# The front of an attention and mixture-of-experts kernel: paired loads, padded similarities, two guesses, reordered search and flag

**Profile.** How to read it: one execution, slowest core, us unless ns; L and a number is a source line. 1 busy time by engine, 2 the same in 40 slices (tenths; PEclk the granted TensorE clock), 3 DMA queues, 4 the chain that set the end, 5 groups by cost and what they waited for, 6 DMA issues and landing times.

```text
span 205.4 us, 3386 instructions
## 1 busy us (share of the span) xinstructions
PE 162.4 (79%) x1139; PEld 153.6 (75%) x1139; DVE 145.0 (71%) x405; ACT 111.3 (54%) x243; POOL 92.9 (45%) x146
## 2 busy tenths in 40 slices
PE   7993000489841979999999999999999999999910
PEld 7552000479840959999999999999999999999900
DVE  2248879767898829958958949949949949946300
ACT  2148589921652017757757847747657667554000
POOL 3066656003370573000881871862863854506370
PEclk9955555558995599999999999999999999999975
DMA  3999000001125126919539639549559420402240
GB/s 75 303 368 359 15 3 0 0 5 48 62 98 209 51 71 175 306 44 320 113 72 356 125 78 378 84 143 333 75 171 322 49 59 8 46 0 26 29 52 0
DMA packets 18419, 25.82 MB, mean 126 GB/s; under 512 B 6816, under 2 KB 12448, under 8 KB 18400
## 3 DMA queue, kind: packets, MB, share of 16 engines
q1 hardware_dynamic: 14544, 20.53, 29.8%
q0 software_dynamic: 3856, 5.06, 14.8%
HBM read 21.35 MB, written 4.49 MB: 126 GB/s over the span
## 4 chain that ended last, share of the span: by engine, by line
PE 69%; DVE 13%; POOL 5%; issue 5%; ACT 3%; DMA 2%; POOLq 0%; DVEq 0%; ACTq 0%
PE ps L540 16%; PE ps L499 11%; PE ps L505 11%; PE ps L500 11%; PE ps L383 3%; PE ps L373 2%; PE ps L489 2%; PE ps L550 2%; ACT att L639 2%; PE ps L411 2%; DMA xg<-xn_rows,gather_ids 2%; PE ps L562 2%; PE ps L414 2%; POOL out L1222 2%; PE ps L376 1%
## 5 line engine op out<-in xcount | busy, mean ns | idle before, releaser
L1222 POOL DMA_INDIRECT out<-y,scatter_ids x24 | 40.1, 1673 | 57.4 <-DVE y L1036 52.8
L499 PE MATMUL ps<-xt_hi,w_hi 128*128 128x288 f32 (+1 forms) x176 | 50.3, 301 | 0.2 <-DVE att L1006 0.2
L500 PE MATMUL ps<-xt_hi,w_lo 128*128 128x288 f32 (+1 forms) x176 | 49.3, 295 | 0.0
L289 DVE TENSOR_TENSOR w_lo<-raw,w_hi 128x688 fp32r<-128x688 f32 (+2 forms) x48 | 39.9, 851 | 0.2
L505 PE MATMUL ps<-xt_lo,w_hi 128*128 128x288 f32 (+1 forms) x176 | 38.0, 297 | 0.0
L1212 POOL DMA_INDIRECT xg<-xn_rows,gather_ids x24 | 27.0, 1125 | 14.2 <-DVE gather_ids L984 7.1
L499 PEld LDWEIGHTS ps<-xt_hi,w_hi 128*128 128x128 f32 (+1 forms) x176 | 32.6, 185 | 0.6 <-DVE att L1006 0.4
L500 PEld LDWEIGHTS ps<-xt_hi,w_lo 128*128 128x128 f32 (+1 forms) x176 | 32.8, 187 | 0.0
L709 ACT CAST w_hi<-raw 128x688 fp32r<-128x688 f32 (+1 forms) x42 | 32.5, 791 | 0.2
L505 PEld LDWEIGHTS ps<-xt_lo,w_hi 128*128 128x128 f32 (+1 forms) x176 | 28.0, 186 | 0.2 <-DVE xt_lo L998 0.2
L540 PE MATMUL ps<-h_hi,w_hi 128*128 128x288 f32 (+1 forms) x84 | 25.2, 304 | 0.0
(11 more groups left out here) (155 smaller groups left out, 288.8 us busy)
## 6 DMA issues: line engine op xcount, KB each, us to landing
raw<-in_down SPq DMA_DIRECT2D x8, 640.0 KB
raw<-in_gate SPq DMA_DIRECT2D x8, 624.0 KB
raw<-in_up SPq DMA_DIRECT2D x8, 624.0 KB
xn_rows<-xn SPq DMA_DIRECT2D x2, 528.0 KB, 3.0
xs<-in_x SPq DMA_DIRECT2D x1, 1024.0 KB, 6.1
raw<-in_down_rest SPq DMA_DIRECT2D x16, 48.0 KB
raw<-in_gate SPq DMA_DIRECT2D x8, 64.0 KB
raw<-in_up SPq DMA_DIRECT2D x8, 64.0 KB
```

The lines of the kernel that those rows point to most:

```text
L289: return ns.tensor_tensor(w_lo[slot][:, c0:c1], raw[slot][:, c0:c1], w_hi[slot][:, c0:c1].bitcast(F32), ALU.subtract)
L499: nc.tensor.matmul(out, w_hi[s][:, c:c + width], xt_hi[:, k, :], start=(k == 0), stop=False)
L500: nc.tensor.matmul(out, w_lo[s][:, c:c + width], xt_hi[:, k, :], start=False, stop=False)
L1222: pool.indirect_dma_start(out=out_rows, in_=y[e % 2][t][:], in_offset=None, out_offset=bass.IndirectOffsetOnAxis(ap=scatter_ids[0:rows, c: ...
```

**Timings so far.**

| what | before |
|---|---|
| median of three runs | 206.72 us |
| the profiled execution, its own time | 207.05 us |
| span from its first to its last instruction | 205.4 us |
| mean granted TensorE clock | 0.865 |
| TensorE, VectorE, ScalarE, GpSimd busy | 162.4, 145.0, 111.3, 92.9 us |
| the last final guess | 30.29 us into the span |
| the first mask | 41.78 us |
| the first symmetrising matmul | 42.72 us |
| token lists gathered, first expert's transposes | about 74.7 us |

**Reference program.**

```python
# x: 4 x 256 x 256, ctx: 4 x 256 x 64; the change acts on the first block only
sim = einsum('bhnd,bhmd->bnm', ctx @ Wq.T, ctx @ Wk.T) / 32        # heads summed: one 256x256 map per batch
k = int(256 * 0.3)                                                 # 76
threshold = top_k(sim, k)[..., -1:]                                # the 76th largest of every row
A = sigmoid(sim) * (sim >= threshold)
A = (A + swapaxes(A, -1, -2)) * 0.5
x = x + (1 - g) * layernorm(x) + g * A                             # g = sigmoid(gamma)
# second block: layernorm, router (8 experts, best 2), gate/up/silu/down of each expert, weighted sum
x = x + moe(layernorm(x))
```

**Change tried.** The loads of Wq and of the first half of the context go to ScalarE's queue, and each half of the context has its own semaphore. The context and M are padded with zeros to 128 rows, so that projections and similarities contract over 128. The statistics and the Sign passes read the similarities in PSUM; the copy to SBUF, which the search still needs, comes before the last Sign pass of a batch. There are two corrections of a guess and not three, with another first guess and a density for each step. The statistics of x move from ahead of the search to between the searches of batches 1 and 2. VectorE issues the masks of batches 0 and 1 before it reads the flag, into x2 so that they can be done again; TensorE gets more filler products. The choice of the threshold takes three broadcast instructions instead of eight small ones.

```diff
-STEPS_OF_GUESS = 3
-GUESS_DENSITY = 130.0
+STEPS_OF_GUESS = 2
+GUESS_AT = 0.58
+GUESS_DENSITY = (120.0, 170.0)
...
-        passes = [(0, 0), (0, 1), (1, 0), (0, 2), (1, 1), (1, 2), (2, 0), (3, 0), (2, 1), (3, 1), (2, 2), (3, 2)]
+        passes = [(0, 0), (0, 1), (1, 0), (2, 0), (1, 1), (3, 0), (2, 1), (3, 1)]
...
-            sp.dma_start(wq_sb[:], wq).then_inc(ctx_loaded, 16)
-            sp.dma_start(wk_sb[:], wk).then_inc(ctx_loaded, 16)
-            sp.dma_start(ctx_sb[:], ctxT).then_inc(ctx_loaded, 16)
+            sp.dma_start(wk_sb[:], wk).then_inc(qk_loaded, 16)
+            sp.dma_start(ctx_sb[0:D, TOK // 2:TOK], ctxT[:, TOK // 2:TOK]).then_inc(ctx_loaded[1], 16)
...
-                nc.tensor.matmul(ps[0:D, PROJ[b], 0:N], m_sb[:], ctx_sb[:, b * N:(b + 1) * N],
+                pe.wait_ge(ctx_loaded[b // BPG], 16)
+                nc.tensor.matmul(ps[:, PROJ[b], 0:N], m_sb[:], ctx_sb[:, b * N:(b + 1) * N],
...
-            keep_clock_up(11, IDS)
-            pe.wait_ge(ctx_loaded, 48)
+            keep_clock_up(4, IDS)
+            pe.wait_ge(qk_loaded, 32)
...
             project(0)
-            for b in range(B):
-                if b < B - 1:
-                    project(b + 1)
-                similarities(b)
+            project(1)
+            project(2)
+            similarities(0)
+            project(3)
+            similarities(1)
+            similarities(2)
+            similarities(3)
...
+            pe.wait_ge(searched, 1)
+            keep_clock_up(11, XNT[0])
             pe.wait_ge(missed_ready, 1)
...
-                    nc.tensor.matmul(ps[:, SIM[b], r * N:(r + 1) * N], ident[:], att[:, b * TPB + r, :],
+                    nc.tensor.matmul(ps[:, SIM[b], r * N:(r + 1) * N], ident[:], x2[:, b * TPB + r, :],
...
-            keep_clock_up(6, XNT[0])
+            keep_clock_up(10, XNT[0])
...
-            copy_sim(0)
-            copy_sim(1)
-            for at, (b, i) in enumerate(passes):
-                if at in (1, 2):
-                    copy_sim(at + 1)
-                act.wait_ge(guess_ready[b], i + 1)
+            act.dma_start(wq_sb[:], wq).then_inc(qk_loaded, 16)
+            act.dma_start(ctx_sb[0:D, 0:TOK // 2], ctxT[:, 0:TOK // 2]).then_inc(ctx_loaded[0], 16)
+            for b, i in passes:
+                if i == STEPS_OF_GUESS - 1:
+                    copy_sim(b)
+                act.wait_ge(guess_ready[b], TPB * (i + 1))
                 for r in range(TPB):
                     j = b * TPB + r
-                    nc.scalar.activation(att[:, j, :], sim[:, j, :], ACT.Sign, scale=-1.0, bias=guess[:, j:j + 1],
+                    nc.scalar.activation(att[:, j, :], ps[:, SIM[b], r * N:(r + 1) * N], ACT.Sign, scale=-1.0, bias=guess[:, j:j + 1],
                                          accum_out=signs[:, j:j + 1]).then_inc(signs_counted, 1)
...
+            nc.vector.memset(m_sb[:], 0.0).then_inc(padded, 1)
+            nc.vector.memset(ctx_sb[D:P, :], 0.0).then_inc(padded, 1)
...
-                dve.wait_ge(sim_copied, b + 1)
+                dve.wait_ge(sim_done, TPB * (b + 1))
                 for r in range(TPB):
-                    nc.vector.bn_stats(stats_sim[:, b * TPB + r, :], sim[:, b * TPB + r, :]).then_inc(dve_step, 1)
+                    nc.vector.bn_stats(stats_sim[:, b * TPB + r, :], ps[:, SIM[b], r * N:(r + 1) * N]).then_inc(dve_step, 1)
...
-                for j in range(NT):
-                    nc.vector.scalar_tensor_tensor(chosen[:, j, :], iota_lo[:, 0:WINDOW], wanted[:, j:j + 1],
-                                                   top[:, j, :], ALU.is_equal, ALU.mult,
-                                                   accum_out=threshold[:, j:j + 1]).then_inc(dve_step, 1)
+                step(nc.vector.tensor_tensor(chosen[:], iota_lo[:, None, 0:WINDOW].to_broadcast(bc),
+                                             wanted[:, :, None].to_broadcast(bc), ALU.is_equal))
+                step(nc.vector.tensor_tensor(chosen[:], chosen[:], top[:], ALU.mult))
+                step(nc.vector.tensor_reduce(threshold[:], chosen[:], AX.X, ALU.add))
...
-            for b in range(B):
-                find_threshold(b)
+            find_threshold(0)
+            find_threshold(1)
+            x_statistics()
+            find_threshold(2)
+            nc.vector.sem_inc(searched, 1)
+            find_threshold(3)
...
+            for b in range(BPG):
+                mask(b, dve_step)
+            steps[0] += BPG * TPB
             dve.wait_ge(missed_seen, 1)
             missed_rows = dve.value_load(missed_any[0:1, 0:1], min_val=0, max_val=1)
             with dve.If(missed_rows > 0):
                 thresholds_in_general()
-            for b in range(B):
-                mask(b)
+                for b in range(BPG):
+                    mask(b, general_step)
+                dve.wait_ge(general_step, (2 * ROUNDS + 1) * NT + 1 + BPG * TPB)
+            dve.wait_ge(dve_step, steps[0])
+            nc.vector.sem_inc(att_ready, BPG * TPB)
+            for b in range(BPG, B):
+                mask(b, att_ready)
...
+            def guess_slopes(b):
...
+                step(nc.gpsimd.tensor_tensor(deviation[:, t], mvs[:, t, 1], half[:, t], ALU.pow))
+                for j in range(b * TPB, (b + 1) * TPB):
+                    nc.gpsimd.tensor_scalar(guess[:, j:j + 1], deviation[:, j:j + 1], GUESS_AT, mvs[:, j, 0:1], ALU.mult,
+                                            ALU.add).then_inc(guess_ready[b], 1)
+                step(nc.gpsimd.tensor_tensor(slopes[:, :, :, t], factors[:, :, :, None].to_broadcast(bc),
+                                             deviation[:, None, None, t].to_broadcast(bc), ALU.mult))
```

More of the change, by code:

```diff
@@ L98, in nth @@
     return NB * e + i + 1
-assert STEPS_OF_GUESS == 3 and B == 4
+assert STEPS_OF_GUESS == 2 and B == 4
 def xattn_moe_kernel(nc, x, ctxT, wq, wk, gamma, routerT, gate, up, down, down_rest, out):
@@ L122, in xattn_moe_kernel @@
         xn = sb("xn", [P, NT, ROW], F32)
-        ctx_sb = sb("ctx_sb", [D, TOK], F32)
+        ctx_sb = sb("ctx_sb", [P, TOK], F32)
         wq_sb = sb("wq_sb", [D, D], F32)
         wk_sb = sb("wk_sb", [D, D], F32)
-        m_sb = sb("m_sb", [D, D], F32)
-        mT = sb("mT", [D, TOK], F32)
+        m_sb = sb("m_sb", [P, P], F32)
+        mT = sb("mT", [P, TOK], F32)
         sim = sb("sim", [P, NT, N], F32)
@@ L133, in xattn_moe_kernel @@
         deviation = sb("deviation", [P, NT], F32)
-        move = sb("move", [P, NT], F32)
         guess = sb("guess", [P, NT], F32)
         guess_base = sb("guess_base", [P, NT], F32)
-        slope = sb("slope", [P, NT], F32)
-        slope_base = sb("slope_base", [P, NT], F32)
         half = sb("half", [P, NT], F32)
+        factors = sb("factors", [P, 2, STEPS_OF_GUESS], F32)
+        slopes = sb("slopes", [P, 2, STEPS_OF_GUESS, NT], F32)
         signs = sb("signs", [P, NT], F32)
@@ L240, in xattn_moe_kernel @@
         htx = xs_room[:, H:H + FB * P].rearrange("p (f t) -> p f t", t=P)
-        x_loaded, ctx_loaded, small_loaded = sem("x_loaded"), sem("ctx_loaded"), sem("small_loaded")
+        x_loaded, qk_loaded, small_loaded = sem("x_loaded"), sem("qk_loaded"), sem("small_loaded")
+        ctx_loaded = [sem(f"ctx_loaded{i}") for i in range(2)]
+        padded = sem("padded")
         raw_loaded = [sem(f"raw_loaded{i}") for i in range(2)]
@@ L261, in xattn_moe_kernel @@
         sim_done, sim_copied, sig_ready = sem("sim_done"), sem("sim_copied"), sem("sig_ready")
-        sim_stats = sem("sim_stats")
+        sim_stats, searched = sem("sim_stats"), sem("searched")
         guess_ready = [sem(f"guess_ready{b}") for b in range(B)]
@@ L387, in _ @@
             pe.wait_ge(const_step, 1)
-            keep_clock_up(11, IDS)
-            pe.wait_ge(ctx_loaded, 48)
+            keep_clock_up(4, IDS)
+            pe.wait_ge(qk_loaded, 32)
             nc.tensor.matmul(ps[0:D, PROJ[0], N:N + D], wq_sb[:], wk_sb[:], start=True, stop=True).then_inc(m_done, 1)
             pe.wait_ge(m_ready, 1)
+            pe.wait_ge(padded, 2)
             project(0)
-            for b in range(B):
-                if b < B - 1:
-                    project(b + 1)
-                similarities(b)
+            project(1)
[5 more added lines that the diff above has]
+            similarities(3)
             pe.wait_ge(const_ready, 1)
@@ L414, in symmetrise @@
                         last = nc.tensor.matmul(ps[:, SIM[b], r * N + c * P:r * N + (c + 1) * P],
-                                                att[:, b * TPB + c, r * P:(r + 1) * P], ident[:],
+                                                x2[:, b * TPB + c, r * P:(r + 1) * P], ident[:],
                                                 start=False, stop=(c == TPB - 1))
@@ L774, in projected @@
                 dve.wait_ge(proj_done, b + 1)
-                nc.vector.tensor_scalar(mT[:, b * N:(b + 1) * N], ps[0:D, PROJ[b], 0:N], 1.0 / 16.0, None, ALU.mult)\
```

(85 more changed lines are left out.)

**Forecast.** A chain of small dependent steps was taken to bound the front, VectorE from about 30 us. Gains of 5.4 + 0.5 + 0.4 + 1.3 = 7.6 us took 206.7 to 199.1 us, range 196.0 to 203.3.

**After the run.** Change in run time: -1.2%.

| what | before | after |
|---|---|---|
| median | 206.72 us | 202.91 us (201.9 to 204.12, 20 runs) |
| the profiled execution, its own time | 207.05 us | 201.98 us |
| span | 205.4 us | 200.3 us |
| mean granted TensorE clock | 0.865 | 0.904 |
| last search ends | 37.86 us | 37.41 us |

The ratio of after to before is 0.9883, with a 95% interval of 0.9851 to 0.9916: faster, but by less than 2%. The medians lie 3.8 us apart and the ratio says 2.4 us, because the 20 runs of before spread from 203.65 to 208.02 us, and those over 1.5% above its fastest are left out of the ratio.

The account below looks back on a forecast made before the run.

Parts of the forecast that it names:

- the last search ends near 32.5 us, 5.4 us off the path: Searches on VectorE: bound by its own work after earlier guesses, they end near 32.5 us instead of 37.9, gaining 5.4 us.
- one wait for the guess of batch 1 until about 18: VectorE, second search: after the first search starts near 13 us, the second waits for its guess until about 18.
- The place of the statistics of x: VectorE between searches: the 3.2 us statistics of x now count inside the path, so it gains less than the guesses.
- The third correction dropped: Guesses ahead of the searches: four Sign passes and their corrections go; last guess near 21.5 us instead of 30.3.
- Behind the search: After the last search: choice in three instructions saves about 0.5 us, flag behind the first four masks about 0.4 us.
- The clock: First symmetrising on TensorE: longer filler raises clock 0.50 to 1.0, halving 3.8 us; VectorE's residuals limit the gain to 1.3 us.
- The risks named: Ways to lose: the general search runs, about 262 us, or filler at half clock delays the symmetrising, 202 us.
- The fallback of the general search: Search: with two corrections one row falls outside the window; general search over eight tiles adds some 60 us, about 262 us.
- The filler at half clock: TensorE before the symmetrising: 21 fillers at 0.49 us last 10.3 us, hold it back up to 2 us, giving 202 us.
- The loads: Front of the kernel: with paired queues for the loads, the projection starts 1.5 to 2 us earlier than 6.86 us.

**Why the prediction was right in its direction and wrong in its size.**

The prediction was 199.1 us, within 196.0 to 203.3, from 7.6 us of gain, with a chance of 0.84 for over 2%. The time fell to 202.91 us, a gain of 3.8 us by medians and of 2.4 us (1.2%) by the ratio; that is within 2%, which had been given 0.11. Up to the token lists, 5.4 us of gain were forecast in the search and 0.45 were measured, 0.9 and 1.03 between the search and the first symmetrising matmul, 1.3 and 2.41 from the clock: 7.6 against 3.89 us. That 202.91 lies inside the range is in part luck: had the clock given the 1.3 us forecast, it would by this estimate have been 204.0, outside the range.

**The main cause of the outcome.** The change leaves out a third of the guessing, and in the same edit it reorders the guesses so that most of this is given back: the search ends only 0.45 us earlier (37.86 to 37.41 us). In the new order GpSimd makes the first guess of batch 2 ahead of the first correction of batch 1, whose Sign pass was done at 15.56 us and taken up at 18.14, and then the first guess of batch 3 and a correction of batch 2 ahead of its last one, whose Sign pass was done at 19.97 and taken up at 22.06. So VectorE stands idle from 19.57 to 22.83 us, and the 3.3 us of statistics of x, moved out of the time before the search, stand behind that idle time and not in it. With those statistics put one search earlier and nothing else changed, the kernel took 199.38 us instead of 202.91. With only the order of the guesses changed back, so that the first correction of batch 1 stands ahead of batch 2's first guess and the second ahead of batch 3's, it took 199.86; with that order and the third correction back as well, 204.3. The dropped correction is thus worth 4.4 us, and the order that came with it costs 3.0. TensorE's clock gave part of what was gained; how much depends on the kernel. The longer filler alone, put into the kernel before, took 204.53 us beside 206.77, but with the short filler the kernel after still took 203.45.

**The step that failed: the last search ends near 32.5 us, 5.4 us off the path.** The prediction had VectorE bound by its own work from 13 us, with one wait for the guess of batch 1 until about 18, and the last guess near 21.5. Measured: the first search started at 15.91 us, the second at 22.83 (forecast 18), and GpSimd ended its last guess at 25.46. The wait was recognised and its length was not. The step counted the work that goes and asked neither how long GpSimd's remaining instructions take nor in which order they stand: in after a first guess takes 1.7 to 2.2 us of GpSimd, a correction 0.6 to 0.9, and four of one and eight of the other fill 9.8 to 25.5 us with no wait longer than 0.73 us. Its instructions for a batch fell from 14 to 10, yet its queue still sets the pace. The Trainium skill, GPSIMD Engine Reference, section 2.1, says that every GpSimd instruction passes a software dispatcher; the trace agrees in kind, with 0.19 us for an instruction on 2 elements a partition and 0.20 for one on 8.

**The place of the statistics of x.** The prediction counted their 3.2 us inside the path, as they were, and took the place as given. It did not ask which idle time they could have filled. That is where 3.5 of the missing 4.9 us were: with the statistics one search earlier the last search ended at 33.93 us, still 1.4 us behind the 32.5.

**The third correction dropped.** It was counted as four Sign passes and their corrections, inside 8.8 us of earlier guesses (30.3 to 21.5). Put back together with the old order of batch 1, it made the kernel 1.4 us slower than after, but 4.4 us slower than the kernel that has the old order of batch 1 and two corrections (204.3 against 199.86). The work saved was worth most of the 5.4 us forecast; the new order kept it from showing.

**Behind the search.** Three instructions for the choice and the flag behind four masks were to give 0.5 + 0.4 us. From the end of the search to the first symmetrising matmul it became 3.83 us from 4.86, so 1.03 us: right in size. The flag put back ahead of the masks costs 0.75 us, a little more than the 0.4 forecast, as the first residual of VectorE, behind all eight masks, came 0.78 us later and the first symmetrising matmul 0.6.

**The clock.** Forecast 1.3 us, measured 2.41 us between the first symmetrising matmul and the use of the logits in the two profiles; under-sized. The two profiles compare one run of each kernel. In the kernel before, the clock stayed at 0.50 from the filler's start at 38.7 until about 47 us, four microseconds into this stage; with the longer filler, from 33.6 us on, it reached 1.00 by 39. The gain depends on when the clock would have risen otherwise: with the short filler in the kernel after, it rose at about 43.5 us, and the kernel was only 0.5 us slower, at 203.45, which the spread of the runs hardly resolves. The Trainium skill, TensorE: Matmul & The Clock Gate, Part 1, says that idle is the slow state, that activity releases it, and that the point of the rise varies between runs of one kernel; for the rises these traces agree in the order of events. For one fall they do not: in the profile of before the clock fell at about 9.9 us while TensorE was busy, and there the measurement decides. Whether the wider spread of the kernel before (203.65 to 208.02, against 201.9 to 204.12) is all due to this is argued and not shown: of 32 of its runs, the 8 at a mean clock of 0.88 to 0.89 took 203.95 to 206.3 us and the 20 at 0.85 to 0.87 took 204.85 to 208.45, but the 4 at 0.95 took 206.96 to 210.38.

**The risks named.** The fallback of the general search did not run: the masks follow the flag. The filler at half clock was to hold the symmetrising back by up to 2 us; it ended at 41.24 us, and the masks of the first two batches at about 41.0, so it cost under 0.3 us. The loads: the projection started at 4.39 us instead of 6.86, 2.5 us earlier (forecast 1.5 to 2), but the first guess came only 1.0 us earlier (11.15 from 12.2), because the first similarities start 2.69 us behind the first projection instead of 1.15: three projections now stand ahead of them, and they follow each other at 0.85 us. Padding, order and loads were not tried apart.

**What to carry to other kernels.**

When a chain over several engines is shortened, write down each engine's queue in order and ask which finished input waits behind other work; the trace of after showed a pass done at 19.97 us and taken up at 22.06. When work is left out, keep the old order first and change it in a second step: here the work left out was worth 4.4 us and the new order cost 3.0, and one measurement of both together hid that. Work with no consumer nearby belongs into the idle time that the trace names, not just between two steps: one line moved was worth 3.5 us, about as much as the whole change (3.8 us by medians). The worth of a filler has to be measured in the kernel where it is to stand: by medians 2.2 us in one and 0.5 us in the other here.

**What the runs showed of the hardware.**

- Reading a flag into a register of VectorE cost 1.50 to 1.51 us of idle time in all three profiles where nothing was queued ahead (the kernel before, the same with the longer filler, and the kernel after with the flag read ahead of all masks). Behind four masks already issued, none of it shows: eight masks took 3.48 us against 3.26 with no interruption, so 0.2 us was left.
- TensorE's granted clock fell to 0.50 at about 9.9 us in the profile of before (1.00 up to 9.5 us, 0.90 from 9.5 to 10.0, 0.50 from 10.0), with TensorE busy 1.50 of 1.50 us from 9.0 to 10.5. In the profile of before with the longer filler, which has the same instructions up to there, it stayed at 1.00 until 13 us and fell at about 13.8. So this fall came at different times in the same work; why is open. It made no difference at the end of the search: the first mask came at 41.78 us in the one and at 41.83 in the other.
- A GpSimd power on 2 elements a partition took 0.69 us, a multiply-and-add on 1 element 0.27 to 0.33 us, other small instructions mostly 0.19 to 0.20 us. Two instructions of a pair of tiles, 0.51 us for the first guess in three batches of after, took 0.99 us in the third batch (16.54 to 17.53), beside VectorE's SCALAR_TENSOR_TENSOR of two tiles in SBUF (16.72 to 17.48). In the kernel with three corrections it took 0.98 us at 19.19 beside the same VectorE instruction at 19.37, and a pair of corrections 1.03 us instead of 0.66 at 25.35 beside that at 25.18. The two went together in all three places; no run tested it.
- The third gather of the token rows, the last that the first expert's transposes wait for, took 3.67 to 4.12 us in the four profiles (the kernel before, and the kernel after with the statistics of x one search earlier, with the flag ahead of all masks, and with three corrections) in which a packet of the instruction queue lies in the same stretch, and 2.68 to 2.70 us in the four without one. It is 1.1 us of the difference between the two profiled executions and of no kernel's making, as far as these eight show; it was seen, not tested.
